# Pair sums on GpSimd in a state-space scan, and Sobel differences moved from VectorE to GpSimd in a diffusion layer

## The edit

In each chunk six pairs of units (ending in units 7, 9, 11, 15, 19 and 29) are added on GpSimd, and TensorE adds only the sum into `y_ps`. The last unit of each half is added one slot earlier. The diffusion layer's units run in one sequence over all four images. Its Sobel differences are made by GpSimd in three additions and subtractions a unit ahead; `sqy` and `sqx` have two buffers for this, the squares come ahead of the norm on ScalarE, and VectorE's `denominator` comes ahead of the first `add_up`.

```diff
+    PAIRED = (7, 9, 11, 15, 19, 29)
...
+        def sum_pair(v):
+
+            wait_unit(pool, hC_done, v)
+            tt(hc[:, v % HC], hc[:, v % HC], hc[:, (v - 1) % HC], ALU.add).then_inc(pair_summed.sem, 1)
...
             if is_chunk(g):
                 make_hC(v)
+                if s in PAIRED:
+                    sum_pair(v)
...
-            wait_unit(pe, hC_done, v)
+            if i in PAIRED:
+                wait_pair(pe, v)
+            else:
+                wait_unit(pe, hC_done, v)
...
-            last.then_inc(y_acc.sem, 1)
+            last.then_inc(y_acc.sem, 2 if i in PAIRED else 1)
...
-            y = v - 3
-            turn = y >= 0 and y < NG * NU
-            if turn and y % N:
-                add_y(y)
+            ahead = [v - 3, v - 2] if s % N == 1 else [] if s % N == 2 else [v - 3]
+            turns = [y for y in ahead if 0 <= y < NG * NU and not joins_next(y)]
+            for y in turns:
+                if y % N:
+                    add_y(y)
...
-    def batch(eng, prep, period, finish):
...
+    def units(prep, period, finish):
+
+        prep(0, 0)
+        for u in range(B * NR):
+            period(u, u % 2, finishes=u > 0, prepares=u + 1 < B * NR, ahead=u + 2 < B * NR)
+        finish(B * NR - 1)
...
+        def period(u, par, finishes, prepares, ahead):
             if finishes:
                 finish_relu(u - 1)
             seed(u, 0)
+            if prepares:
+                squares(u + 1, 1 - par)
             if ahead:
-                norm(b, u + 2, par)
+                norm(u + 2, par)
             seed(u, 1)
             if prepares:
-                squares(u + 1)
                 first_reciprocal(u + 1)
...
+        def sobel(u, par):
+
+            cells = "p k r w -> p (k r) w"
+            wait(pool, rows_done, u, 3)
+            tt(dif_two[:, :, :, 0:W + 1].rearrange(cells), row_dif[:, :, :, 0:W + 1].rearrange(cells),
+               row_dif[:, :, :, 1:W + 2].rearrange(cells), ALU.add).then_inc(sobel_done.sem, 1)
+
+        def sobel_ends(u, par):
+
+            cells = "p k r w -> p (k r) w"
+            wait(pool, chan_done, u - 2, 5)
+            wait(pool, side_done, u - 2, 3)
+            wait(pool, coef, u - 2, 6)
+            wait(pool, sobel_done, u, 1)
+            tt(sqy[:, par].rearrange(cells), dif_two[:, :, :, 0:W].rearrange(cells),
+               dif_two[:, :, :, 1:W + 1].rearrange(cells), ALU.add).then_inc(sobel_done.sem, 1)
+            tt(sqx[:, par].rearrange(cells), row_sum[:, :, :, 2:W + 2].rearrange(cells),
+               row_sum[:, :, :, 0:W].rearrange(cells), ALU.subtract).then_inc(sobel_done.sem, 1)
...
             merge_sides(u, 0)
             if ahead:
                 rows(u + 2, par)
+                sobel(u + 2, par)
             merge_sides(u, 1)
+            if ahead:
+                sobel_ends(u + 2, par)
             add_source(u, par, 2)
...
             side_pair(u, par, 0)
             if prepares:
-                sobel(u + 1)
+                denominator(u + 1, 1 - par)
             add_up(u, 0)
-            if prepares:
-                denominator(u + 1)
```

More of the change, by code:

```diff
@@ L334, in mixer_layer @@
     hC_done = signal("hC_done", NU)
+    pair_summed = signal("pair_summed", len(PAIRED))
     y_acc = signal("y_acc", NU)
@@ L383, in slots, with joins_next, wait_pair @@
                 yield g, s, g * NU + s
+    def joins_next(v):
+        return v % NU + 1 in PAIRED
+    def wait_pair(eng, v):
+        t, s = v // NU, v % NU
+        eng.wait_ge(pair_summed.sem, t * len(PAIRED) + PAIRED.index(s) + 1)
     @block.sync
@@ L516, in make_hC @@
                 pool.wait_ge(c_loaded[v // CG % 2], 16 * (v // CG // 2 + 1))
-            wait_unit(pool, y_acc, v - HC)
+            if v >= HC and joins_next(v - HC):
+                wait_pair(pool, v - HC + 1)
+            else:
+                wait_unit(pool, y_acc, v - HC)
             tt(hc[:, v % HC], hh[:, v % HH],
                c_wide[:, v // CG % 2, v % CG].unsqueeze(1).broadcast_to([P, MH, T]), ALU.mult).then_inc(hC_done.sem, 1)
+        def sum_pair(v):
+            wait_unit(pool, hC_done, v)
+            tt(hc[:, v % HC], hc[:, v % HC], hc[:, (v - 1) % HC], ALU.add).then_inc(pair_summed.sem, 1)
         for g, s, v in slots():
@@ L1012, in _ @@
                 spread_B(v + 2)
-            y = v - 3
-            turn = y >= 0 and y < NG * NU
-            if turn and y % N:
-                add_y(y)
+            ahead = [v - 3, v - 2] if s % N == 1 else [] if s % N == 2 else [v - 3]
[3 more added lines that the diff above has]
+                    add_y(y)
             stage(g, s)
-            if turn and y % N == 0:
-                add_y(y)
+            for y in turns:
+                if y % N == 0:
+                    add_y(y)
 K_STEPS, DT, BN_EPS, GN_EPS1 = 5, 0.2, 1e-3, 1e-5
@@ L1068, in diffusion_layer @@
     root_bias = sb("root_bias", [P, 1])
-    g2_now = sb("g2_now", [P, 2])
     with (
@@ L1146, in diffusion_layer @@
     row_dif = sb("row_dif", [P, KC, ROWS, W + 2])
-    sqy = sb("sqy", [P, KC, ROWS, W])
-    sqx = sb("sqx", [P, KC, ROWS, W])
+    dif_two = sb("dif_two", [P, KC, ROWS, W + 2])
+    sqy = sb("sqy", [P, 2, KC, ROWS, W])
+    sqx = sb("sqx", [P, 2, KC, ROWS, W])
     den = sb("den", [P, KC, ROWS, W])
@@ L1215, in diffusion_layer @@
     out_stored = signal("out_stored", 16)
-    batch_norm = ctx.enter_context(nc.semaphore("batch_norm"))
     sums_open = ctx.enter_context(nc.semaphore("sums_open"))
@@ L1227, in diffusion_layer, with place @@
     block = ctx.enter_context(nc.Block())
-    def batch(eng, prep, period, finish):
[L1232 to L1242, removed]
+    def place(u):
+        return u // NR, u % NR
+    def units(prep, period, finish):
[3 more added lines that the diff above has]
+        finish(B * NR - 1)
     @block.sync
@@ L1247, in _, with load @@
             sp.sem_inc(s.sem, LEAD * s.per)
-        def load(b, r, u, top=False, bottom=False):
+        def load(u):
             wait(sp, hs_done, u - 1, 1)
-            if top:
+            b, r = place(u)
+            if r == 0:
                 sp.dma_start(xh[:, :, 1:], x1_rows[b, :, :, 0:ROWS + 1, :]).then_inc(xh_loaded.sem, 16)
                 sp.dma_start(xh[:, :, 0:1], x1_rows[b, :, :, 1:2, :]).then_inc(xh_loaded.sem, 16)
-            elif bottom:
+            elif r == NR - 1:
                 sp.dma_start(xh[:, :, 0:ROWS + 1], x1_rows[b, :, :, H - ROWS - 1:H, :]).then_inc(xh_loaded.sem, 16)
@@ L1259, in load, with load_residual, store, prep @@
                 for k in range(KC):
-                    sp.dma_start(xh[:, k], x1_rows[b, :, k, bass.ds(r * ROWS - 1, ROWS + 2), :]
+                    sp.dma_start(xh[:, k], x1_rows[b, :, k, r * ROWS - 1:r * ROWS + ROWS + 1, :]
                                  ).then_inc(xh_loaded.sem, 16)
-        def load_residual(b, r, u):
+        def load_residual(u):
             wait(sp, added, u - 1, 1)
[L1265 to L1271, removed]
+            b, r = place(u)
+            sp.dma_start(xres[:], x1_rows[b, :, :, r * ROWS:(r + 1) * ROWS, :]).then_inc(xres_loaded.sem, 16)
+        def store(u):
             wait(sp, ot_done, u, 1)
-            sp.dma_start(out_tok[b, bass.ds(r * M, M), :].rearrange("(q p) c -> p q c", p=P), ot[:]
+            b, r = place(u)
+            sp.dma_start(out_tok[b, r * M:(r + 1) * M, :].rearrange("(q p) c -> p q c", p=P), ot[:]
                          ).then_inc(out_stored.sem, 16)
-        def period(b, r, u, par, finishes, prepares, ahead, bottom=False, last_load=False):
+        def prep(u, par):
+            load(u)
+            load(u + 1)
+        def finish(u):
+            load_residual(u)
+            store(u)
+        def period(u, par, finishes, prepares, ahead):
             if ahead:
-                load(b, r + 2, u + 2, bottom=last_load)
+                load(u + 2)
             if finishes:
[L1280 to L1287, removed]
+                finish(u - 1)
+        units(prep, period, finish)
         wait(sp, out_stored, B * NR - 1, 16)
@@ L1291, in _, with norm @@
     def _(act):
-        def norm(b, u, par):
-            scale, bias = g2_now[:, 0:1], g2_now[:, 1:2]
+        def norm(u, par):
+            b, r = place(u)
+            scale, bias = g2_scale[:, b:b + 1], g2_shift[:, b:b + 1]
             def put(dst, columns):
@@ L1323, in seed, with squares @@
             nc.scalar.copy(flat(state(it + 1)), flat(src2[:])).then_inc(seeded.sem, 1)
-        def squares(u):
+        def squares(u, par):
+            qy, qx = flat(sqy[:, par]), flat(sqx[:, par])
             wait(act, sobel_done, u, 2)
-            nc.scalar.activation(flat(sqy[:]), flat(sqy[:]), ACT.Square, scale=0.5).then_inc(squared.sem, 1)
+            nc.scalar.activation(qy, qy, ACT.Square, scale=0.5).then_inc(squared.sem, 1)
             wait(act, sobel_done, u, 3)
-            nc.scalar.activation(flat(sqx[:]), flat(sqx[:]), ACT.Square, scale=0.5).then_inc(squared.sem, 1)
```

(89 more changed lines are left out.)

## The computation

```python
# layer 0, with d_inner = 512, N = 16 states, L = 16384 tokens for each of 4 images
def step(h, inp):
    u_t, d_t, B_t, C_t = inp
    h = jnp.exp(d_t[..., None] * A) * h + (d_t * u_t)[..., None] * B_t[:, None, :]
    y = jnp.einsum('bdn,bn->bd', h, C_t)          # sum over the 16 states
    return (h, y)
# layer 1
gy = bot[:, :, :-2] + 2 * bot[:, :, 1:-1] + bot[:, :, 2:] - (top[:, :, :-2] + 2 * top[:, :, 1:-1] + top[:, :, 2:])
gx = top[:, :, 2:] + 2 * mid[:, :, 2:] + bot[:, :, 2:] - (top[:, :, :-2] + 2 * mid[:, :, :-2] + bot[:, :, :-2])
Dx = 1.0 / (gy * gy / LAM2 + 1.0); Dy = 1.0 / (gx * gx / LAM2 + 1.0)
for _ in range(5):
    prev = h
    h = D * (c0 * h0 - 2.0 * E * h + cm_x * jnp.roll(h, 1, axis=2) + cp_x * jnp.roll(h, -1, axis=2)
             + cm_y * jnp.roll(h, 1, axis=3) + cp_y * jnp.roll(h, -1, axis=3))
    h = h + D * (2.0 * DT) * fsrc
    h0 = prev
```

## The kernel as it stood

| stretch, us from the start | TensorE busy | VectorE | ScalarE | GpSimd | granted clock |
|---|---|---|---|---|---|
| 5000 to 10000, scan layer | 4604.30 | 4510.72 | 3207.40 | 3747.79 | 0.98 |
| 10000 to 15000, scan layer | 4600.53 | 4512.66 | 3214.51 | 3752.37 | 0.98 |
| 20000 to 24800, diffusion layer | 4201.70 | 4381.23 | 1839.52 | 3314.29 | 0.96 |
| whole span | 22504.0 | 22725.8 | 13720.7 | 18127.8 | |

### One profiled run, no edit

The page is one execution under the profiler, slowest core; times in us unless marked ns, Lnnn a source line. Parts: engine busy times, 40 slices in busy tenths (PEclk is TensorE's granted clock), DMA queues, the critical chain, the costliest instruction groups (busy, mean ns, idle before and its releaser), DMA issues. The chain is left out here.

```text
span 25271.3 us, 205982 instructions
## 1 busy us (share of the span) xinstructions
PE 22504.0 (89%) x59676; PEld 10406.6 (41%) x59676; DVE 22725.8 (90%) x19425; ACT 13720.7 (54%) x26650; POOL 18127.8 (72%) x9859
## 2 busy tenths in 40 slices
PE   4999999999999999999999999989889888988898
PEld 1444444444444444444444444433333333333333
DVE  7999999999899999998999999979989998998999
ACT  3666666666666666666666666643333333333433
POOL 3777777777777777777777777767767776776776
PEclk9999999999999999999999999999999999999999
DMA  4222222222222222222222222210000000000000
GB/s 145 80 78 80 80 78 80 80 80 79 79 80 80 79 79 80 80 79 78 80 80 78 78 80 80 78 45 27 29 27 29 27 28 28 27 30 27 29 27 27
DMA packets 474988, 1597.46 MB, mean 63 GB/s; under 512 B 37905, under 2 KB 237969, under 8 KB 338689
## 3 DMA queue, kind: packets, MB, share of 16 engines
q1 hardware_dynamic: 473856, 1584.29, 17.8%
HBM read 1445.74 MB, written 138.41 MB: 63 GB/s over the span
## 5 line engine op out<-in xcount | busy, mean ns | idle before, releaser
L518 POOL TENSOR_TENSOR hc<-hh,c_wide 128x1024 f32<-128x1024 f32 x4096 | 9647.4, 2359 | 3952.0 <-DVE hh L768 3950.5
L768 DVE TENSOR_TENSOR_SCAN hh<-dA_ps,hh 128x1024 f32<-128x1024 f32 x4096 | 9347.2, 2282 | 275.5 <-ACT dA_ps L563 275.5
L853 PE MATMUL y_ps<-hc,ident 128*128 128x512 f32 x16384 | 7885.5, 604 | 0.0
L563 ACT ACTIVATE dA_ps<-delta,decay 128x511 f32<-128x511 f32 x8192 | 5316.3, 681 | 1801.1 <-DVE hh L768 1796.3
L759 DVE TENSOR_TENSOR hh<-du,B_ps 128x1022 f32<-128x1022 f32 x4096 | 4925.9, 1203 | 737.0 <-PE B_ps L843 637.3
L853 PEld LDWEIGHTS y_ps<-hc,ident 128*128 128x128 f32 x16384 | 3166.3, 194 | 2994.4 <-issue 2690.1
L843 PE MATMUL B_ps<-bc,select 96*128 96x512 bf16 x4096 | 1593.9, 389 | 562.9 <-DVE hh L759 550.2
L1730 PE MATMUL work_b<-sn,taps 128*128 128x508 f32 (+2 forms) x4608 | 2003.4, 588 | 31.8 <-issue 31.8
L1730 PE MATMUL work_a<-sn,taps 128*128 128x508 f32 (+2 forms) x4608 | 2009.0, 589 | 15.1
L886 PE MATMUL G<-xi,conv_of 128*128 128x512 f32 x4096 | 1925.2, 592 | 3.0 <-ACT xs L607 2.3
L1501 POOL TENSOR_TENSOR q_mid<-q_mid,src 128x1024 f32<-128x1024 f32 x384 | 908.0, 2365 | 1395.0 <-DVE q_mid L1569 1395.0
(11 more groups left out here) (201 smaller groups left out, 34457.5 us busy)
## 6 DMA issues: line engine op xcount, KB each, us to landing
c_wide<-c_dram SPq DMA_DIRECT2D x1024, 1024.0 KB, 4.6
xh<-x_dram SPq DMA_DIRECT2D x240, 384.0 KB, 4.8
stat_x<-in_x SPq DMA_DIRECT2D x32, 2048.0 KB, 7.8
xt<-in_x SPq DMA_DIRECT2D x128, 512.0 KB, 5.8
xr<-in_x SPq DMA_DIRECT2D x128, 512.0 KB, 5.7
x_dram<-x SPq DMA_DIRECT2D x128, 512.0 KB, 6.7
xres<-x_dram SPq DMA_DIRECT2D x128, 512.0 KB, 5.4
out<-ot SPq DMA_DIRECT2D x128, 512.0 KB, 3.3
```

The costliest lines, as they stand in the source:

```text
L518: tt(hc[:, v % HC], hh[:, v % HH], c_wide[:, v // CG % 2, v % CG].unsqueeze(1).broadcast_to([P, MH, T]), ALU.mult).then_inc(hC_done.sem, 1)
L563: last = nc.scalar.activation(dA_ps[:, v % 2, k, 1:T], delta[:, t % 2, m, 1:T], ACT.Exp, scale=decay[:, m, n:n + 1])
L768: nc.vector.tensor_tensor_scan(states, dA_ps[:, v % 2].rearrange("p k t -> p (k t)"), states, 0.0, ALU.mult, ALU.add).then_inc(scan_done.s ...
L853: last = nc.tensor.matmul(y_ps[:, k], ident[:], hc[:, v % HC, k], start=(n == 0), stop=(n == N - 1))
```

## Expected

VectorE was taken as the chain in the diffusion layer and as never idle long in the scan layer, its waits there ended by TensorE. Sum: 25,278 - 770 - 410 - 150 = 23,950 us; range 23,350 to 24,650 us.

## On the chip

Faster: a run takes 3.2% less time than it did.

The changed kernel takes 24456.99 us (median of 4 runs, 24449.89 to 24460.65), the kernel before 25277.82 us: a ratio of 0.9675 with a 95% interval of 0.9658 to 0.9692, 821 us less.

The account below looks back on a forecast made before the run.

Parts of the forecast that it names:

- Scan layer, counted at 770 us: Scan layer: fewer y_ps matmuls on TensorE and an earlier addition save 6 of VectorE's 10.2 us waiting a chunk, 770 us.
- The price on GpSimd: Scan layer: six GpSimd additions a chunk, each about 2.36 us, 14 us a chunk, on an engine 75% busy.
- a late product would hold TensorE: Scan layer: GpSimd falls behind where it also scales and gates, and its late product then holds TensorE.
- Sobel differences, counted at 410 us: Diffusion layer: three Sobel operations leave VectorE, 5.6 us a unit, of which 3.2 us counted as saved, 410 us.
- One sequence of units, counted at 150 us: Diffusion layer: running units in one sequence removes three serial starts of a batch, estimated 50 us each, 150 us.

## Looking back

### Why the prediction was right in its direction and range, and too high in its gain

The main cause of the measured gain is the relief of TensorE in the scan layer: with the six pair sums alone, the kernel before went from 25279 to 24773 us, 507 of the 821 us. Adding the last unit of each half a slot earlier gave 108 us alone, and the diffusion layer became 198 us shorter by the two traces, nearly all of it at the starts of the images. Moving the Sobel differences gave nothing.

**Scan layer, counted at 770 us, measured 618 us.** The mechanism held: VectorE sets the pace, its idle time was ended by TensorE, and taking matmuls from TensorE shortens it. The term was mis-sized: 6 us a chunk were counted as saved and 4.8 were. VectorE's waits, as us a chunk (idle time over 10,000 us divided by the chunks in it), for B_ps, the values of B that TensorE spreads into PSUM, for y_ps, the sums over the states that TensorE adds up, and for ScalarE's exponentials:

| | for B_ps | for y_ps | for the exponentials | chunk |
|---|---|---|---|---|
| before | 5.4 | 4.8 | 2.2 | 127.1 |
| earlier addition alone | 8.3 | 0.0 | 2.8 | 126.3 |
| pair sums alone | 4.0 | 3.0 | 1.6 | 123.1 |
| after | 5.1 | 0.0 | 2.7 | 122.3 |

The row of the earlier addition shows what a wait is worth by itself. It takes the whole wait for y_ps away and gives most of it to B_ps, since TensorE is as late as before. With the pair sums TensorE is less late, and both waits fall. About 10 us of matmuls a chunk were taken away for 4.0 us. The trace of the pair sums alone shows where the rest went: TensorE's busy time fell by 8.9 us a chunk (from 9204.8 us in 78.7 chunks to 8781.9 us in 81.25), 4.0 us of it made the chunk shorter, and the other 4.9 us became idle time of TensorE, which rose from 10.1 to 15.0 us a chunk. So TensorE is not late in every slot: before, it was itself idle for 4.1 us a chunk in front of B_ps (324.0 us in 78.7 chunks), and 6.3 us with the pair sums. And the longest single wait for B_ps in a chunk, 1.8 us on average at unit 23, stayed at 1.8 us.

**The price on GpSimd.** 14 us a chunk were expected, and 14.2 were measured (1157.7 us in 81.8 chunks). That a late product would hold TensorE did not come true: the weight loads of y_ps waited 78.0 us for a product before and 20.2 us after, in 10,000 us each, and 0.7 us with the pair sums alone. GpSimd does lag more: at its latest unit it takes 6.7 us on average from the end of the scan to the end of the product, where the latest unit before took 5.9 us. But TensorE starts to add that product only 13.8 us after the scan, and that covers it.

**Sobel differences, counted at 410 us, measured 0.** This is the step that failed. The prediction saw that VectorE and GpSimd delay each other when both read SBUF alone, and that the new GpSimd work comes beside the operations that make the diffusivities, but it let 3.2 of the 5.6 us a unit survive. All of it was lost: the first of the five steps became 4.47 us shorter (15.01 to 10.54 us), the step with the diffusivities 4.47 us longer (16.67 to 21.14 us). No run shows a reason why the two amounts had to be equal. Three VectorE operations of 1.22 us each became 3.26, 2.80 and 2.91 us, each ending 1.1 us after a GpSimd operation did, while the one ahead of them fell from 2.23 to 1.42 us. With the last two GpSimd operations cut to one column, which leaves most of the gradients out, the kernel took 24037 us, and with the same two in full but at the end of the period, where VectorE works with an operand in PSUM, 24065 us, 392 us less than the changed kernel. So the Sobel move could be worth those 392 us, and its place in the order took them away.

Even so placed, the move gains 3.2 us a unit (64.84 to 61.60 us), not 5.6. By the traces, the difference lies in GpSimd's subtraction `merge_sides`, which was there before and stayed. Of the 5.6 us, 1.9 us was VectorE's delay by it in the first step (3.09 us instead of 1.22). After the change VectorE waits there 0.82 us for the result of that subtraction and 0.27 us for TensorE. In the step with the diffusivities the new first Sobel addition lets it start 1.5 us later, and it now delays the second of the four operations by 2.0 us instead of the first by 1.0. No run had this first addition alone elsewhere. That 3.2 us is also the figure that was counted is luck: it was counted for the order that gained nothing.

The Trainium skill, "SBUF — State Buffer", section "Who interferes with whom", says that a VectorE instruction with two SBUF inputs contends with a GpSimd instruction that reads SBUF, and that one with at most one SBUF input, outside the 2-port performance modes, does not; its section "Summary: rules for kernel authors" says that the second one to issue is blocked until the first finishes. The trace agrees: the three operations with both inputs in SBUF grew by 1.6 to 2.0 us, and the additions into state_ps, with one input in PSUM, took 1.23 us in both kernels, also while a GpSimd subtraction ran.

**One sequence of units, counted at 150 us, measured 193 us.** The start of an image cost VectorE 128.8 - 64.5 = 64.3 us where 50 were estimated without a row behind them, three times; the largest single wait there was 33.95 us for TensorE's coefficients. No run had this part alone; the 193 us are read from the two traces.

The terms add up to 1330 us counted against 821 measured. The time lies in the range of 23,350 to 24,650 us that was given, in its slower part: the width of the range took in a term of 410 us that came to nothing, and that it was wide enough for this is not worked out in the prediction.

### What to carry to other kernels

Taking away a wait gains little where the engine that was waited for stays as late: VectorE lost its whole wait for y_ps to a mere reordering and got most of it back a few slots later, while less work for TensorE gave nearly five times as much. When work moves from VectorE to GpSimd, look at what VectorE does at that moment: here, beside operations with both inputs in SBUF, the two engines took turns, and the same work beside operations on PSUM cost next to nothing (24,065 us, against 24,037 us with it cut to one column). A delay by a GpSimd operation that stays is not saved with the VectorE operation that suffered it, but can move to another. Three serial starts of a loop are found in a timeline at once, and are worth removing before anything finer.

### What the runs showed of the hardware that was not expected

When both engines have a row of operations with both inputs in SBUF, the turns are strict in this trace: VectorE, GpSimd, VectorE, GpSimd, one operation each, so that each of GpSimd's also grew by about 1 us (1.90 to 2.87 us), VectorE's by 1.6 to 2.0 us. And GpSimd's two Sobel operations take 1.90 us for 128x1024 elements when nothing is in their way, against 2.36 us for a product of the same size; both of their inputs are read in rows with a gap between them. The pair sums, additions of that size without the gaps, also took 2.36 us, so it is not the addition that is faster. Whether the gaps are the reason was not tried.
